# The passage to the output stage: order of three copies on ScalarE, place of one transposition, and twenty added transpositions of the identity

## What was changed

ScalarE's copies behind the last tile change places: the logarithm of the gates comes first, then the high part of the last tile's query, then the copy of the slot weights, and the rounding of the context (2048 columns) comes last. TensorE transposes the identity twenty times into a bank that it fills only afterwards, before it waits for the attention weights of output tile 0. The transposition of tile 0's values moves from behind all four attention quarters to between the second and the third.

```diff
+WARMING = 20
...
             t = TILES - 1
-            context_high(act, keep, keep["ctx_hi"], 0)
             act.wait_ge(S["gate_input"], 1)
             act.activation(v["log"], v["one_plus"], ACT.Ln).then_inc(S["gate_function"], 1)
+            late_q_hi(t)
             late_w_out(t - 1)
-            late_q_hi(t)
+            context_high(act, keep, keep["ctx_hi"], 0)
             act.wait_ge(S["kept_stats"], TILES)
...
         pe.wait_ge(keep["wvu_lo"], 1)
+        for _ in range(WARMING):
+            pe.transpose(po[2][:, 0:P], ident[:], ident[:])
         pe.wait_ge(T["att_hi"], TILES + 1)
         pe.wait_ge(T["att_lo"], TILES + 1)
         pe.wait_ge(T["hidden"], TILES)
         for n in range(4):
+            if n == 2:
+                pe.wait_ge(S["scaled"], 1)
+                pe.transpose(turn_ps[0][:, P:2 * P], az[0][:, P:2 * P], ident[:]).then_inc(S["turned"], 1)
             attended(0, 0, n, 0)
-        pe.wait_ge(S["scaled"], 1)
-        pe.transpose(turn_ps[0][:, P:2 * P], az[0][:, P:2 * P], ident[:]).then_inc(S["turned"], 1)
```

## The program it belongs to

```python
# x: (4, 1024, 2048), ctx: (4, 64, 2048), all float32
Q = layernorm(x) @ Wq.T + bq;  K = ctx @ Wk.T + bk
x = x + tanh(g_xattn) * softmax(Q @ K.T / sqrt(2048)) @ ctx        # attention over 64 context rows

h = layernorm(x)                                                   # the memory block
query = h @ fWq.T                                                  # 64 wide
scores = (query @ Wr.T) @ (aux_keys @ Wr.T).T / sqrt(48) + log_rel # 512 slots, top 8 are kept
w = softmax(query @ aux_keys[top].T / 8 + log_rel[top])
aux = (w @ aux_values[top]) @ Wvd.T @ Wvu.T                        # 128 wide between Wvd and Wvu
u = clip(0.5 * log1p(var(h)) / mean(log1p(var(h))) + 2.5 * sigmoid(gelu(h @ Wu1.T + bu1) @ Wu2.T + bu2), 0, 5)
gate = sigmoid(w1 * clip((u - 0.5) / 1.5, 0, 1) + gb); gate = where(gate < 0.05, 0, gate)
out = x + tanh(g_ffn) * (h + gate * aux)
```

## The kernel as it stood

| | value |
| --- | --- |
| measured, median of 3 | 1058.85 us |
| the profiled execution's own time | 1058.39 us |
| its span in the profile | 1056.3 us |
| TensorE (PE) busy, share of the span | 1029.2 us, 97% |
| VectorE (DVE) busy | 742.2 us, 70% |
| ScalarE (ACT) busy | 562.9 us, 53% |
| GpSimd (POOL) busy | 171.1 us, 16% |
| mean granted TensorE clock | 0.995 |

### One profiled run, no edit

The page is one execution under the profiler, slowest core; times in us unless marked ns, Lnnn a source line. Parts: engine busy times, 40 slices in busy tenths (PEclk is TensorE's granted clock), DMA queues, the critical chain, the costliest instruction groups (busy, mean ns, idle before and its releaser), DMA issues.

```text
span 1056.3 us, 19143 instructions
## 1 busy us (share of the span) xinstructions
PE 1029.2 (97%) x6730; PEld 983.4 (93%) x6730; DVE 742.2 (70%) x1863; ACT 562.9 (53%) x884; POOL 171.1 (16%) x357
## 2 busy tenths in 40 slices
PE   6999999998999999999999999999999997999998
PEld 6999999998999999999999999999999996788886
DVE  4888667465847676676767677676767767888886
ACT  4644778546635455464544545454554544555553
POOL 0000000000012322223222222323222234000000
PEclk9999999999999999999999999999999999999999
DMA  8777756789299966754454935447453549999998
GB/s 233 167 160 205 269 182 254 269 317 300 59 254 222 234 144 148 188 118 121 95 143 109 209 97 119 119 100 196 120 146 92 119 160 315 366 365 401 398 422 360
DMA packets 258373, 219.02 MB, mean 207 GB/s; under 512 B 220564, under 2 KB 232884, under 8 KB 244664
## 3 DMA queue, kind: packets, MB, share of 16 engines
q1 hardware_dynamic: 248536, 180.68, 59.8%
q10 hardware_dynamic: 9216, 33.56, 8.1%
q0 software_dynamic: 576, 4.19, 1.0%
HBM read 174.10 MB, written 54.79 MB: 217 GB/s over the span
## 4 chain that ended last, share of the span: by engine, by line
PE 89%; DMA 4%; DVE 3%; ACT 1%; issue 1%; DVEq 1%; SPq 1%; ACTq 0%
PE tk_bank L59 24%; PE tk_bank L61 24%; PE tk_bank L60 24%; PE tk_bank L106 3%; PE tk_bank L1890 3%; PE tk_bank L1892 3%; PE tk_bank L1235 2%; DMA k_rows<-in_Wk_dram 2%; PE tk_bank L1219 1%; PE tk_bank L1220 1%; PE tk_bank L1226 1%; DMA b_weights<-scratch_b 1%; PE tk_bank L1270 1%; PE tk_bank L1271 1%; DVE tk_bank L405 1%
## 5 line engine op out<-in xcount | busy, mean ns | idle before, releaser
L59 PE MATMUL tk_bank<-b_weights,k_turned 128*128 128x384 f32 (+2 forms) x1056 | 347.7, 329 | 2.1 <-DVE b_weights L937 1.4
L60 PE MATMUL tk_bank<-b_weights,k_turned 128*128 128x384 f32 (+2 forms) x1056 | 339.0, 321 | 0.0
L61 PE MATMUL tk_bank<-b_weights,k_turned 128*128 128x384 f32 (+2 forms) x1056 | 338.9, 321 | 0.0
L59 PEld LDWEIGHTS tk_bank<-b_weights,k_turned 128*128 128x128 f32 x1056 | 198.7, 188 | 5.8 <-DVE b_weights L937 1.6
L60 PEld LDWEIGHTS tk_bank<-b_weights,k_turned 128*128 128x128 f32 x1056 | 198.9, 188 | 1.4
L61 PEld LDWEIGHTS tk_bank<-b_weights,k_turned 128*128 128x128 f32 x1056 | 198.4, 188 | 0.0
L1337 ACT ACTIVATE k_turned<-tk_bank 128x512 fp32r<-128x512 f32 x124 | 70.6, 594 | 50.0 <-DVE tk_bank L1553 50.0
L1553 DVE STREAM_TRANSPOSE tk_bank<-k_rows 128x512 f32<-128x512 f32 x128 | 87.6, 708 | 8.6 <-DMA k_rows<-in_x_dram 8.3
L1366 ACT ACTIVATE k_rows<-tk_bank 128x512 f32<-128x512 f32 x31 | 18.6, 599 | 117.6 <-PE tk_bank L1226 117.6
L1561 DVE TENSOR_TENSOR k_turned<-tk_bank,k_turned 128x512 fp32r<-128x512 f32 x124 | 79.8, 685 | 0.9
L59 PE MATMUL tk_bank<-k_turned,a_T 128*128 128x256 f32 x256 | 73.7, 288 | 4.4 <-DVE a_T L383 3.9
(11 more groups left out here) (300 smaller groups left out, 2308.3 us busy)
## 6 DMA issues: line engine op xcount, KB each, us to landing
k_rows<-in_x_dram SPq DMA_DIRECT2D x32, 1024.0 KB, 4.8
k_rows<-in_x_dram SPq DMA_DIRECT2D x128, 256.0 KB, 4.6
late_x<-in_x_dram SPq DMA_DIRECT2D x18, 1024.0 KB, 10.0
out_dram<-late_x ACTq DMA_DIRECT2D x36, 512.0 KB, 14.5
k_rows<-in_Wq_dram SPq DMA_DIRECT2D x16, 1024.0 KB, 4.9
early_x<-in_x_dram SPq DMA_DIRECT2D x14, 1024.0 KB, 8.2
out_dram<-early_x ACTq DMA_DIRECT2D x28, 512.0 KB, 13.2
k_rows<-in_Wk_dram SPq DMA_DIRECT2D x40, 256.0 KB, 4.9
```

The source lines that it names most:

```text
L59: pe.matmul(out, lh, rh, start=start, stop=False, skip_group_check=skip)
L60: pe.matmul(out, lh, rl, start=False, stop=False, skip_group_check=skip)
L61: return pe.matmul(out, ll, rh, start=False, stop=stop, skip_group_check=skip)
```

## Measured

New time over old: 0.9974, so close to no change.

| | before | after |
| --- | --- | --- |
| measured, median | 1059.82 us | 1056.93 us |
| ratio, with its 95% interval | | 0.9974 (0.9965 to 0.9984) |
| the profiled execution's own time | 1058.39 us | 1055.69 us |
| its span | 1056.3 us | 1053.6 us |
| mean granted clock in it | 0.995 | 0.998 |

What follows compares the result with a forecast made beforehand. TensorE, starved by VectorE and ScalarE between last token tile and output stage, then sets the end. Turning 0.7, query 0.5 and clock 3.2 sum to 4.4 us, from 1058.85 to 1054.5 us, range 1053.2 to 1058.2 us.

Steps and rivals of the forecast that it cites:

- The clock: Behind TensorE's pause before attention of tile 0: clock likelier than not stays at 2.4 GHz, returning most of 3.4 us.
- Its condition the other way round: If the clock falls all the same, only about 1.2 us of gain is left, near 1057.6 us.
- Turning the values between the quarters: Tile 0's values turned between quarters 1 and 2: attention covers copy and subtraction, so TensorE's 0.69 us wait goes; 0.7 us.
- The query first: ScalarE copies the query first: VectorE's 0.58 us wait ends, GpSimd's subtractions move later onto the gate chain; 0.5 us net.
- GpSimd on the gate chain: GpSimd's 4.98 us of subtractions come some 2.5 us later, onto VectorE's gate chain, whose operations stretch beside them.
- The prediction's worst case: GpSimd's subtractions and hidden-units product stretch the gate chain; scaled values 1.5 us later, TensorE waits, clock falls: 1061.2 us.
- Behind tile 2 nothing is lost: After the passage TensorE sets the end, so what it gains there should arrive whole.

## Review

### Why the prediction was right on the side and too high on the size

**The main cause of the gain, by what each part is worth when it alone is taken out, is TensorE's clock, held by the twenty transpositions of the identity.** The stretch spoken of below runs from the last turning of the slot weights to the turning of tile 2's operands, and took 22.12 us before and 19.39 us after. With the other two parts in place and without the transpositions, the clock fell to half while TensorE still waited (0.80 over 885 to 890 us, 0.52 over the next 5 us), and the kernel took 0.9986 of the time before, against 0.9974 with them. The stretch was 20.55 against 19.39 us, 1.16 us more; with the old order of the copies put back it was 0.30 us more, and with the turning put back 0.04 us. With the new order of the copies alone the stretch was 22.24 us, and with the transpositions added 19.43 us, 2.81 us less. By the traces the clock is thus worth 1.2 to 2.8 us, by what else stands in the passage; by the timed ratios it is 0.5 to 1.3 us. The mean clock of all timed executions bears the mechanism out: 0.994 to 0.995 in the three kernels without the transpositions, 0.997 to 0.998 in the six with them.

How the gain divides among the parts is less sure than that. Each ratio has an interval of 1.0 to 1.6 us to either side. The transpositions alone gave 0.9995 and the new order of the copies alone 0.9985, the other way round than the traces have it (stretch 20.46 and 22.24 us). So the ranking rests on single traces and on the removal of one part at a time, and the timed executions don't separate the two parts.

The Trainium skill, in the page TensorE: Matmul & The Clock Gate, Part 4: PE-mode transpose, says that a transposition does not count as TensorE being busy in the same way as a product. The measurement here shows that it counts for something: twenty transpositions leave the clock at 1.00 from 885 to 900 us in the first profiled execution, with 32 all nine timed executions have a mean clock of 0.998 or more, and without any it fell in all three profiled executions. How much one counts beside a product, no run here shows.

**The clock: right in kind, sized too high.** The forecast took 3.4 us of full-speed work lost between 890 and 900 us and counted on 3.2 of it, where the traces give 1.16 us and the ratios 1.3 us. This is the term that failed most. Its condition the other way round, that 1.2 us be left if the clock fell, was near what came without the transpositions: 0.9986, which is 1.5 us. Two things came between:

- Work lost to the clock isn't time lost wherever TensorE would have waited anyway. At full clock it stood 0.94 us between quarters 1 and 2 for the scaled values, and 0.59 us more at tile 1, whose low part VectorE had not finished; at half clock both waits vanished. Behind the first stored-values product the passage took 7.62 us before and 6.04 us after, a gain of 1.58 us.
- Twenty transpositions hold the clock only in some executions. The forecast had them leave about 1 us of the pause idle; they took 2.35 us of a pause of 4.0 us and left 1.67 us, with 0.94 us more between the quarters. In a second profiled execution of the changed kernel the clock fell at 892 us for some 3.4 us, and the stretch was 20.27 us instead of 19.39. The Trainium skill, in TensorE: Matmul & The Clock Gate, Part 1, What's actually happening, says that the activity watch runs freely and isn't started by the kernel, so that the point of change differs between runs; the two executions agree, with the same waits and a fall in one alone. With 32 transpositions no timed execution had a mean clock below 0.998, for a ratio of 0.9972.

**Turning the values between the quarters, forecast 0.7 us: worth nothing here.** With the turning put back behind all quarters and the rest as changed, the stretch was 19.43 against 19.39 us and the ratio 0.9975 against 0.9974. The forecast named the condition itself, that the scaled values be there after two quarters, and counted the gain although another of its terms moved attention forward, which broke it: attention was at that point at 891.2 us, and the values were there at 892.3 us. What sets the first stored-values product is the end of the gate chain plus the turning, the copy and the subtraction; a wait of 0.94 us took the place of one of 0.69. With the transpositions in place and the old order of the copies, where attention starts 1.3 us later, the new place of the turning does shorten the stretch, from 20.46 to 19.69 us.

**The query first, forecast 0.5 us net: right in size, for partly another reason.** With the old order put back and the rest as changed the stretch was 19.69 us, 0.30 more, and the ratio 0.9981, 0.7 us more. The forecast read a 0.58 us wait for ScalarE; the low part of the query came 1.34 us earlier, since the logarithm's table load moved from 881.21 us, behind the context's rounding, to 877.97 us, into idle time, and since the query no longer waits for the context's DMA. Alone, without the transpositions and the new place of the turning, the order shortened nothing in the one traced execution (22.24 against 22.12 us), which was the slowest of twelve, but all twelve together gave 0.9985 (0.9972 to 0.9998), 1.6 us less. So it may be worth more than the 0.5 us; the traces don't show where the rest arises.

**GpSimd on the gate chain: forecast as a danger, and it took back what the query had gained.** The prediction's worst case was that GpSimd's work would delay the scaled values by 1.5 us. They came 0.2 us later than before although the query came 1.34 us earlier. GpSimd's subtractions for the context, which came 2.16 us later than before, stretched three gate operations from 0.69 to 1.70 us. In the old order they had stretched two earlier ones instead, which took 0.46 us in the changed kernel and 1.57, 2.50 and 2.61 us in the three traces of that order. What the subtractions cost by themselves was not tried. With GpSimd's 1.29 us product held until the values were scaled, the gate operation beside it took 0.19 and not 1.17 us, the stretch was 18.43 us, and the kernel took 0.9967 of the time before. The Trainium skill, in GPSIMD Engine Reference, section 8. Key points, says that GpSimd shares its SBUF interfaces with VectorE and collides with instructions of two SBUF inputs or in a two-port mode. The one stretched by the product has two such inputs, and the trace agrees; the three beside the subtractions have one, and whether they run in such a mode no run here shows.

**The sum.** Attention 0.92 us earlier, 0.23 us less from there to the first stored-values product, and 1.58 us less behind it are the 2.73 us by which the stretch shortened (22.12 to 19.39); the timed executions say 2.75, with an interval of 1.7 to 3.7 us, so that the agreement to 0.02 us is partly luck. Behind tile 2 nothing is lost, as the forecast said: before and after stay 2.71 to 2.75 us apart to the last tile.

What stays open: with the transpositions alone the trace shows 1.66 us less and the timed executions 0.5 us (ratio 0.9995, 0.9981 to 1.0009), and with the new order of the copies alone it is 0.12 us more and 1.6 us less; which executions lose the clock with twenty transpositions was not foreseen from any row. By the mean clocks the kernel before itself seems to lose it only in most executions: of 35 timed executions five have a mean clock of 0.998 and take 1057.3 us on average, the other thirty 1059.8 us. Part of these 2.5 us can come from waits and falls elsewhere: in one execution of the changed kernel a longer wait in the second stage cost 1.8 us and the clock fell behind it.

### What to carry to other kernels

When several parts of a change act on one joint, find the one event that ends the joint last and price the parts together: here the gate chain ended no earlier, and so 0.9 us of earlier attention and 0.7 us of earlier turning became one wait. Price a fallen clock by the work that was on the path at that time, minus the waits that full speed will uncover, and not by all of the work lost. Before moving work on one engine, look at which of its followers on GpSimd will then run beside VectorE's short operations.

### What the runs showed of the hardware

- Transpositions of a constant helped to keep the granted clock at 2.4 GHz: with 2.35 us of them within a pause of 4 us it stayed there in two of three profiled executions of the changed kernel, and with 3.66 us of them all nine timed executions had a mean clock of 0.998 or more. Without any the clock fell to 1.2 GHz in three of three profiled executions, in two of them before TensorE had resumed work. The same idle times (1.66 and 0.94 us) led to a fall in one execution and to none in another.
- A fallen clock can cost less than it shows: 0.88 us of time for the fall from about 892 to 895.4 us in the second profiled execution of the changed kernel, where the two windows of 2 us had 0.52 and 0.63.
- One 1.29 us instruction of GpSimd held a 0.19 us instruction of VectorE for 1.17 us: the one ended at 891.53 us, the other at 891.58 us.
- The logarithm's table load (1.28 us) ran directly behind the activation ahead of it and didn't wait for the logarithm's own input: it started at 877.97 us, and the input was there at 880.2 us.
